# Graph attention block with two norms: another order of the first groups on VectorE, GpSimd and ScalarE

## The diff under test

Three places of the order change. On GpSimd, `scores(3)` is issued ahead of `probabilities(2)`. On VectorE, the second half of the logit sums of group 3 is issued directly behind the first half, ahead of `exp_sums(2)` and `inverses(2)`. On ScalarE, `hidden_2(0)` is written in front of the loop, and the others at the end of the loop's body.

```diff
@@ gpsimd
-            for g in range(3):
+            for g in range(2):
                 scores(g)
                 shifted_scores(g)
                 probabilities(g)
+            scores(2)
+            shifted_scores(2)
             scores(3)
+            probabilities(2)
             shifted_scores(3)
             for n in range(1, LAST):
                 scores(n + 3)
@@ vector
             e_half(2, 1)
             maxima(2)
             e_half(3, 0)
+            e_half(3, 1)
             exp_sums(2)
             inverses(2)
-            e_half(3, 1)
             maxima(3)
             e_half(4, 0)
             e_half(4, 1)
@@ scalar
             exponentials(2)
             leaky_e(3)
+            hidden_2(0)
             for n in range(1, LAST):
-                hidden_2(n - 1)
                 normalised(n - 4)
                 sx_copy(n)
                 exponentials(n + 2)
...
                 logs(n - 1)
                 root(n - 1)
-            hidden_2(LAST - 1)
+                hidden_2(n)
             sx_half(0)
             sx_half(1)
```

## The computation

```python
Wh = h @ W
Whc = Wh.reshape(B, C, k, Fd)                       # k = 64
e = leaky(squeeze(Whc @ a, -1), 0.2)
blocks = adj.reshape(B, C, k, C, k)[:, idx, :, idx, :]   # diagonal blocks
scores = softmax(blocks * e[..., :, None], axis=-1)
out = einsum('bcij,bcjf->bcif', scores, Whc)
y = leaky(out @ W1 + b1, 0.01)
y = leaky(y @ W2 + b2, 0.01)
z = y @ W3 + b3 + out
z = (z - mean(z)) / sqrt(var(z) + 1e-5) * ln_g + ln_b
result = layernorm(x + z)                           # over the 128 features
```

## Where the time went without the edit

| what | value |
|---|---|
| median, lowest, highest of 3 runs | 188.62, 186.19, 188.66 us |
| the profiled execution, time and span | 187.4 us, span 185.6 us |
| mean granted clock of TensorE | 0.965 |
| TensorE matmul busy | 166.7 us (90%) |
| VectorE, ScalarE, GpSimd busy | 161.3, 160.3, 140.2 us (87%, 86%, 76%) |
| chain that ended last, by engine | PE 81%, DVE 5%, ACT 5%, DMA 3%, POOL 2% |
| HBM read, written | 21.43 MB, 8.39 MB |

### Profiler output for the unedited kernel

One profiled execution on the slowest core, in us unless ns is written; L12 is line 12 of the kernel. 1 busy time (PEld: TensorE's weight loads), 2 busy tenths in 40 slices (PEclk: granted clock), 3 DMA queues, 4 the chain that ended last, 5 costly groups with the idle time before them and its releaser, 6 DMA issues.

```text
span 185.6 us, 4554 instructions
## 1 busy us (share of the span) xinstructions
PE 166.7 (90%) x1014; PEld 126.8 (68%) x1014; DVE 161.3 (87%) x990; ACT 160.3 (86%) x596; POOL 140.2 (76%) x237
## 2 busy tenths in 40 slices
PE   2849899999999999999999999999999999999500
PEld 1335667877777777778777778877777777788300
DVE  1485579999999999999999999999999999877992
ACT  2256699999999999999999999999999999989921
POOL 4233566589988888888888888898888888994331
PEclk9988999999999999999999999999999999999955
DMA  4999999778878666666666666777644111222113
GB/s 105 222 191 198 202 200 210 204 193 221 223 214 240 195 186 191 181 183 182 180 186 175 177 190 184 197 198 202 188 126 149 39 45 57 84 86 64 57 57 113
DMA packets 70091, 30.12 MB, mean 162 GB/s; under 512 B 20016, under 2 KB 70064, under 8 KB 70064
## 3 DMA queue, kind: packets, MB, share of 16 engines
q1 hardware_dynamic: 68496, 29.31, 61.5%
q10 hardware_dynamic: 1568, 0.53, 1.3%
HBM read 21.43 MB, written 8.39 MB: 161 GB/s over the span
## 4 chain that ended last, share of the span: by engine, by line
PE 81%; DVE 5%; ACT 5%; DMA 3%; POOL 2%; issue 2%; SPq 1%; DVEq 0%; ACTq 0%
PE y_ps L818 16%; PE sx_ps L806 15%; PE z_ps L834 14%; PE y_ps L813 14%; PE z_ps L828 14%; PE pt_ps L796 4%; PE z_ps L823 3%; DMA adj<-in_adj 3%; ACT sq_junk L650 1%; DVE stats L419 1%; ACT y L636 1%; POOL score L265 1%; POOL score L259 1%; POOL prob L252 1%; ACT pT L623 1%
## 5 line engine op out<-in xcount | busy, mean ns | idle before, releaser
L279 POOL TENSOR_SCALAR o<-r,rstd,nmr 128x128 f32<-128x128 f32 x95 | 41.3, 448 | 8.0 <-DVE nmr L461 5.7
L806 PEld LDWEIGHTS sx_ps<-pT,x 128*128 128x128 f32 x248 | 33.2, 195 | 15.4 <-issue 13.0
L271 POOL TENSOR_TENSOR u<-x,b_bc 128x512 f32<-128x512 f32 x32 | 40.7, 1275 | 0.0
L402 DVE SCALAR_TENSOR_TENSOR z_ps<-z_ps,rstd,g_bc 128x128 f32<-128x128 f32 x128 | 36.3, 351 | 0.2
L331 DVE CUSTOM_DVE_ANT_0 e_junk<-xe,own_ps 128x128 f32<-128x128 f32 x128 | 34.6, 278 | 1.3 <-DMA xe<-in_x 1.3
L818 PE MATMUL y_ps<-y,W_sb 128*128 128x512 f32 x62 | 34.8, 642 | 0.1
L650 ACT ACTIVATE sq_junk<-z_ps 128x128 f32<-128x128 f32 x124 | 32.5, 276 | 2.0 <-PE z_ps L834 0.7
L806 PE MATMUL sx_ps<-pT,x 128*128 128x128 f32 x248 | 33.7, 280 | 0.5 <-ACT pT L623 0.5
L259 POOL TENSOR_TENSOR score<-adj,e_lk 128x256 f32<-128x256 f32 x32 | 19.6, 613 | 19.0 <-ACT e_lk L616 14.2
L834 PEld LDWEIGHTS z_ps<-W3c,y 128*128 128x128 f32 x248 | 31.5, 191 | 3.1 <-issue 1.0
L834 PE MATMUL z_ps<-W3c,y 128*128 128x128 f32 x248 | 32.9, 275 | 0.7 <-ACT y L642 0.7
(11 more groups left out here) (99 smaller groups left out, 245.9 us busy)
## 6 DMA issues: line engine op xcount, KB each, us to landing
x<-in_x SPq DMA_DIRECT2D x32, 256.0 KB, 3.2
xe<-in_x SPq DMA_DIRECT2D x63, 128.0 KB, 3.5
out<-o SPq DMA_DIRECT2D x31, 256.0 KB, 3.1
adj<-in_adj SPq DMA_DIRECT2D x64, 64.0 KB, 2.8
out<-o SPq DMA_DIRECT2D x2, 128.0 KB, 2.3
W_sb<-in_L_gnn_W ACTq DMA_DIRECT2D x3, 64.0 KB, 3.3
xe<-in_x ACTq DMA_DIRECT2D x1, 128.0 KB, 3.9
W_sb<-in_L_gnn_W SPq DMA_DIRECT2D x1, 64.0 KB, 1.9
```

The costliest lines, as they stand in the source:

```text
L271: pool.tensor_tensor(u[g % 4][:, :, :], xt[g % RING][:, :, :], each_tile(b_bc), ALU.add).then_inc(u_made, 1)
L279: last = pool.tensor_scalar(o[g % RING][:, s, :], r[g % RING][:, s, :], rstd[(g + 1) % RING][:, 1, s:s + 1], nmr[g % RING][:, s:s + 1], op ...
L402: last = V.scalar_tensor_tensor(z, z, rstd[g % RING][:, 0, s:s + 1], g_bc[:, :], op0=ALU.mult, op1=ALU.mult)
L806: last = T.matmul(sx_ps[:, s * P:(s + 1) * P], xt[g % RING][:, s, :], pT[g % 2][:, s, :, :].rearrange("p t i -> p (t i)"), start=True, sto ...
```

## Forecast, written ahead of the run

The prediction took TensorE to bound the kernel from about 24 us on, so only holes in the fill could be won: 188.62 - 0.7 = 187.9 us, range 185.4 to 188.9 us.

## On the chip

Change in run time: -0.59%.

The changed kernel took 186.42 us (median of 20 runs, 185.62 to 187.31), the kernel before, in runs beside it, 187.48 us (median of 20, 186.19 to 189.39). The ratio is 0.9941, 95% interval 0.992 to 0.9961: 0.6% or 1.06 us less.

A forecast was written before the change was run, and what follows sets the result against it.

The forecast's parts named there:

- TensorE bound from 24 us on: Whole kernel after the fill: TensorE busy 80.00 us between 90 and 170 us, so only holes in the fill can be won.
- The first hole: TensorE at 20.46 us: product with W3 for group 0 waited 0.68 us for y2, held behind leaky e of group 3.
- The third edit: ScalarE: y2 of group 0 written ahead of the loop keeps its place in the order, so no effect.
- GpSimd's part: GpSimd: scores of group 3 (0.61 us) go first, about 1 us earlier; probabilities of group 2 slip to about 19.2 us, costing nothing.
- The size of the gain: TensorE in the fill: the hole of 0.68 us closes, perhaps 0.1 us behind it; 0.7 us taken off the time.
- The base: Time of the whole kernel before, taken as 188.62 us; repeated runs of it spread from 186.19 to 188.66 us.
- A late input of group 3: GpSimd waits for e of group 3; transpose of group 2 slips about 1 us, to 189.6 us; chance of slower 0.01.

## Looking back

### Why the prediction came true, and what it had too small

**The main cause, shown.** The gain of 1.06 us (187.48 to 186.42 us, ratio 0.9941) comes from the fill of the pipeline, between 17 and 24 us, where TensorE stood idle twice (by the profile 0.68 us before 20.46 us and 0.14 us before 23.71 us), and both of these holes hung on the logits e of group 3. ScalarE works in a fixed order. In it the leaky function of e of group 3 (leaky e) stands in front of the output of the second layer of group 0 (y2), for which TensorE's product with W3 waits. The exponentials of group 3, which need GpSimd's scores, stand in front of the output of the first layer of group 1 (y1), for which layer 2 of group 1 waits. With VectorE's move alone the kernel took 187.36 us against 187.41 us, with GpSimd's move alone 187.51 us; with both it took 186.22 us. Each alone is worth nothing measurable, both together 1.19 us. VectorE's move, which sums the second half of the logits of group 3 earlier, lets ScalarE make y2 of group 0 0.9 us earlier and closes the hole in front of the product with W3; but without GpSimd's move, which makes the scores of group 3 ahead of the probabilities of group 2, ScalarE then idles 1.21 us before the exponentials of group 3, and TensorE loses 0.94 us a little later, at layer 2 of group 1. TensorE's clock does not make the gain: with six more filler products on TensorE, which kept it up in the traces of both kernels, the kernel before took 186.93 us and the one with both moves 185.73 us.

**TensorE bound from 24 us on: right.** The forecast was that only holes in the fill can be won, and that TensorE, busy 80.00 of 80 us between 90 and 170 us, carries such a gain to the end. Layer 2 of group 1 came 1.10 us earlier with both moves (22.61 against 23.71 us), and the span ended 1.0 us earlier (184.6 against 185.6 us).

**The first hole and its cause: right.** It was read as y2 of group 0 standing behind leaky e of group 3 in ScalarE's order, with leaky e near 18.4 us and y2 near 18.7 us after the change. In the trace with both moves they came at 18.31 and 18.81 us. The Trainium skill, in Perfetto Trace Analysis, section Tensor Engine Instruction, calls ScalarE's queue strictly first in, first out; the trace agrees, as layer 2 of group 0 was done at 18.68 us and y2 waited until 19.63 us behind an operation that had nothing to do with it.

**The third edit is none: right.** The text on ScalarE moves, the order does not, and without that edit the ratio to the kernel before was 0.994 (186.22 us), with it 0.9941 (186.42 us).

**GpSimd's part: right in direction, underrated.** The prediction said that GpSimd's move costs nothing and lets ScalarE's queue move forward about 1 us with the scores of group 3. With both moves the scores came at 18.64 instead of 19.75 us. It costs nothing indeed: with it alone the probabilities of group 2 slipped from 19.06 to 20.20 us, while their transpose ran at 22.17 us. But its work was told in passing, and the sum took its gain from the first hole alone, when neither move gave a measurable gain without the other: the first hole pays only if the exponentials of group 3 come earlier too.

**The size of the gain: the step that was too small.** The term was the hole of 0.68 us "and perhaps 0.1 us behind it", of which 0.7 us went into the sum; it measured 1.06 us, with an interval of about 0.7 to 1.5 us. It took the idle time in the row as the length of the hole. In the trace before, at 62.27 us, a group of eight matmuls is recorded as 1.06 us long while the next matmul starts 0.89 us after it; the bias product that stands in front of the first hole is recorded as 0.38 us long, where in the trace with both moves the next one starts 0.21 us after it. So a record reaches about 0.17 us into what follows, and idle time beside it comes out that much too short. Start to start, the hole of 0.68 us was 0.84 us, the second, of which 0.14 us show as idle, 0.28 us, and 0.07 us more lay between the product with W3 and the next layer 1: 1.19 us. The profile itself says that the ends of matmuls are modelled. The Trainium skill says so too (Perfetto Trace Analysis, section Tensor Engine Instruction: the reported start is where the matmul begins to fetch its data, the reported end is an estimate), and the overlapping records agree with it. The 1.19 us lie inside the interval of the measured gain, which cannot tell them from 1.06 us.

**The base: the larger error of the forecast time.** 187.9 us was 188.62 us, the median of three runs, less the gain. Twenty runs gave 187.48 us for the same kernel, 1.14 us lower, so most of the distance to 186.42 us was there before any reasoning about the change. The range reached down to 185.4 us because of the scatter of three runs, and held; but 187.48 us, no gain at all, lay in it too, so the time alone does not speak for the mechanism. The traces and the kernels with one move do.

**A late input of group 3: did not happen.** The way to a slower time was that GpSimd waits for e of group 3 while the probabilities of group 2, and with them their transpose on TensorE, slip behind it. In the profiled execution of the changed kernel it did wait 2.05 us for e of group 3, and TensorE did not wait at all from 19 us on.

### What to carry to other kernels

A hole in a pipelined engine is closed only when every chain that ends just behind it is early too: before moving one operation, ask what the next operation of the bottleneck engine waits for, here y1 of group 1 behind exponentials that another engine held back. Two moves that each measure as nothing can be worth 0.6% together, so trials of one edit at a time would have discarded both here. Size a hole on TensorE by the starts of its matmuls, compared with the same pair of operations in the steady part, and take the base time from many runs when the gain looked for is below the scatter of a few.

### What the runs showed of the hardware

TensorE's clock drops in the fill, and not at the same place in each run. In the trace before, TensorE idled 1.95 us after 9.2 us, the granted clock was 0.63 of full speed from 11 to 15 us (1.2 GHz for most of it), the first product with x took 2.05 us, and the clock was back at 2.4 GHz by 16 us; layer 1 of group 0, at 15.32 us, took 1.18 us. In the profiled execution of the changed kernel the two filler products at 11.4 us already took 1.06 us (0.59 us before) and layer 1, at 15.44 us, still 2.05 us, and layer 2 of group 1 started 0.93 us later than in the trace of the kernel with both moves, which has the same instructions in the same order (23.54 against 22.61 us). That is about as much as the change brings, and it explains why the two profiled spans, 185.5 and 185.6 us, look alike.

A drop of the granted clock is not always recorded. The windows of three kernels over the same 4 us, TensorE alone (us, busy, granted clock, DMA share, GB/s). The kernel before:

```profile
11.00:15.00 4.00, 3.37 (x14) 0.63 1.06 211
```

Both moves, the text of ScalarE as before:

```profile
11.00:15.00 4.00, 3.82 (x14) 0.57 1.10 243
```

The changed kernel:

```profile
11.00:15.00 4.00, 3.90 (x14) 1.00 0.95 225
```

The last one says full speed, while its first product with x took 2.04 us, as in the other two, and its layer 1 took 2.05 us, twice the 1.02 us of layer 1 of group 1 at 21.56 us. Durations of like matmuls were the surer sign. The Trainium skill warns of this in TensorE: Matmul & The Clock Gate, section Seeing it yourself, where throttle events in a trace are called unreliable; this trace, by its durations, is a case of it.

Six more filler products between 9 and 11 us kept the clock up in both profiled executions (the first product with x took 1.13 us), and while 18 runs of the kernel before lay between 186.79 and 189.53 us, 12 runs of it with these products lay between 186.64 and 187.21 us. The median gained 0.4% (ratio 0.996, 0.9933 to 0.9988); how much of that is the clock and how much the earlier start of work behind it stays open.
